# Destination blocks at half groups of 64 units: 496 gathers a fold, each folded as two 64-row halves

**Profiler page.** The page is one execution under the profiler, slowest core; times in us unless marked ns, Lnnn a source line. Parts: engine busy times, 40 slices in busy tenths (PEclk is TensorE's granted clock), DMA queues, the critical chain, the costliest instruction groups (busy, mean ns, idle before and its releaser), DMA issues.

```text
span 9564.5 us, 215672 instructions
## 1 busy us (share of the span) xinstructions
PE 7558.0 (79%) x45189; PEld 6293.9 (66%) x45190; DVE 5735.8 (60%) x18774; ACT 3500.4 (37%) x11044; POOL 4966.0 (52%) x5138
## 2 busy tenths in 40 slices
PE   3788888887466777767699698888898886898887
PEld 2555555555255555555599688776788775888777
DVE  5777777776744444444488645665445666545666
ACT  4555555554122222222211443000343000447994
POOL 2777777776077777777700002775001775004773
PEclk6555555555755555555599899997799998999997
DMA  3555555545022222222277587556487556786554
GB/s 104 148 151 152 153 150 152 153 135 73 21 66 66 65 66 65 66 65 66 62 232 230 173 257 227 157 156 99 145 258 230 157 158 106 222 258 202 157 157 78
DMA packets 916778, 1347.54 MB, mean 141 GB/s; under 512 B 236099, under 2 KB 728861, under 8 KB 916607
## 3 DMA queue, kind: packets, MB, share of 16 engines
q1 hardware_dynamic: 592816, 754.91, 26.2%
q0 software_dynamic: 238880, 579.40, 24.4%
q10 hardware_dynamic: 85040, 12.78, 0.7%
HBM read 810.68 MB, written 535.77 MB: 141 GB/s over the span
## 4 chain that ended last, share of the span: by engine, by line
DMA 29%; issue 24%; POOL 16%; PE 15%; DVE 8%; ACT 3%; DVEq 3%; SPq 1%; POOLq 1%; ACTq 0%
DMA units_dram<-G 13%; PE banks L882 10%; POOL rows_dram L629 10%; DMA BIG<-units_dram,idx_u 8%; DMA G<-table,idx_st 6%; POOL G L568 4%; POOL BIG L577 3%; ACT G L1138 2%; DVE AGG L1322 2%; DVE Z L1345 1%; DVEq L1306 1%; PE banks L899 1%; DMA rows_dram<-H,idx_st 1%; DVE CT L1634 1%; DVE prod L1354 1%
## 5 line engine op out<-in xcount | busy, mean ns | idle before, releaser
L577 POOL DMA_INDIRECT BIG<-units_dram,idx_u x1632 | 1611.8, 988 | 2768.2 <-issue 2619.8
L629 POOL DMA_INDIRECT rows_dram<-H,idx_st x1664 | 1629.3, 979 | 514.6 <-issue 488.9
L568 POOL DMA_INDIRECT G<-table,idx_st x1664 | 1595.6, 959 | 547.4 <-issue 383.7
L882 PE MATMUL banks<-BIG,CT 128*128 128x96 f32 x8704 | 1211.8, 287 | 172.9 <-DVE CT L1634 94.3
L882 PE MATMUL banks<-BIG,S 128*128 128x96 f32 x8704 | 1201.8, 286 | 171.9 <-DVE S L1634 95.5
L882 PEld LDWEIGHTS banks<-BIG,CT 128*128 128x128 f32 x8704 | 1078.3, 197 | 293.0 <-DVE CT L1634 228.0
L882 PEld LDWEIGHTS banks<-BIG,S 128*128 128x128 f32 x8704 | 1076.4, 197 | 281.3 <-DVE S L1634 211.5
L1138 ACT ACTIVATE G<-banks 128x384 f32<-128x384 f32 x1632 | 798.6, 490 | 879.7 <-DMA units_dram<-G 737.5
L707 PE MATMUL banks<-WE,CT 32*128 32x192 f32 x3328 | 791.7, 597 | 392.5 <-DVE Z L1345 368.8
L1634 DVE TENSOR_TENSOR CT<-iota_row,BIG 128x512 f32<-128x512 f32 x1088 | 751.5, 691 | 478.2 <-DMA BIG<-units_dram,idx_u 401.2
L1634 DVE TENSOR_TENSOR S<-iota_row,BIG 128x512 f32<-128x512 f32 x1088 | 750.9, 690 | 377.4 <-DMA BIG<-units_dram,idx_u 342.3
(11 more groups left out here) (287 smaller groups left out, 11633.7 us busy)
## 6 DMA issues: line engine op xcount, KB each, us to landing
units_dram<-G SPq DMA_DIRECT2D x1632, 192.0 KB, 3.2
rows_dram<-blank SPq DMA_DIRECT2D x182, 600.0 KB
BIG<-rows_dram SPq DMA_DIRECT2D x272, 400.0 KB, 3.7
Z<-src_dram SPq DMA_DIRECT2D x306, 256.0 KB, 4.1
BIG<-dst_dram SPq DMA_DIRECT2D x416, 128.0 KB, 3.1
CT<-in_eaT SPq DMA_DIRECT2D x1664, 16.0 KB
G<-table,idx_st POOLq DMA_INDIRECT x1664
rows_dram<-H,idx_st POOLq DMA_INDIRECT x1664, 2.4
```

The lines of the kernel that those rows point to most:

```text
L568: return pool.indirect_dma_start(out=G[:, u, 0:width], out_offset=None, in_=src_table, in_offset=bass.IndirectOffsetOnAxis(ap=idx_st[:, u: ...
L577: pool.indirect_dma_start(out=RD[:, r % DR_SLOTS, :], out_offset=None, in_=units_dram, in_offset=bass.IndirectOffsetOnAxis(ap=idx_u[:, par ...
L629: pool.indirect_dma_start(out=rows_dram, out_offset=bass.IndirectOffsetOnAxis(ap=idx_st[:, u:u + 1], axis=0), in_=MSG[:, u, :], in_offset= ...
L882: last = mm(PS[r % 4][:, 0:F], HOT[r % 4][:, u, :], rows[u], start=(u == 0), stop=(u == UNIT - 1))
```

**Starting point.**

| what | value |
|---|---|
| time, median of 3 runs | 9562.35 us (9559.39 to 9572.4) |
| the profiled execution's own time | 9566.28 us |
| its span in the trace | 9564.5 us |
| busy share of the span: PE, DVE, POOL, ACT | 79%, 60%, 52%, 37% |
| chain of waits: DMA, issue, POOL, PE, DVE | 29%, 24%, 16%, 15%, 8% |

**Task.**

```python
x, src, dst            # (12500, 96) f32; 200000 edges: src, dst in 0..12499, sorted by dst
edge_index = stack([src, dst])
x = _layernorm(x + gated_mlp(x, edge_index, edge_attr_32))   # layer 0: sum over edges into dst
x = _layernorm(x + segment_sum(edge_weight[:, None] * x[dst], src))   # layer 1: sums into src
# layer 2: two graph convolutions; a self loop joins every node
#   conv(h, W, b) = segment_sum((h @ W)[src] * dinv[src] * dinv[dst], dst) + b
x = _layernorm(x + batch_norm_and_convs(x, edge_index))
# layer 3: agg = segment_sum(x[src] * edge_weight[:, None], dst)
x = _layernorm(x + concatenate([x, agg], -1) @ mlp_w.T + mlp_b)
```

**Change tried.** In the destination order a block now begins at any half group, 64 units. The program's bound on the number of gathers of a fold falls from 544 to 496; the first fold, in source order, stays at 544. The two halves of a gather can belong to two blocks: each half has its own matmuls over 64 rows, its own bank and its own add. The index stage looks up a block for each half.

```diff
+HUNITS = UNITS // 2
+DGROUPS = 496
+DROUNDS = DGROUPS // FR
...
-            for k in range(2):
-                part = slice(k * LISTED // 2, (k + 1) * LISTED // 2)
-                mm(PS[4 + k][0:1, 0:LISTED // 2], ones[0:NREAL, 0:1], GC2[:, part], start=True, stop=True)
+            for k in range(3):
+                part = slice(k * HLISTED // 3, (k + 1) * HLISTED // 3)
+                mm(PS[4 + k][0:1, 0:HLISTED // 3], ones[0:NREAL, 0:1], GC2[:, part], start=True, stop=True)
...
                 for j in range(PAIR_GROUPS):
-                    last = mm(PS[6][:, j:j + 1], CMP[:, j, :], DEL[:, ds(d[j], 1)], start=True, stop=True)
+                    for h in range(2):
+                        last = mm(PS[6][:, j:j + 1], CMP[:, j, h, :], DEL[:, ds(d[2 * j + h], 1)], start=(h == 0), stop=(h == 1))
...
+            def fold_halves(n, i, r):
+                pe.wait_ge(fold_hot, i * FR + (folded(n) + r + 1))
+                pe.wait_ge(fold_added, i * (2 * FR) + (added(n) + 2 * r - 2))
+                for u in range(UNIT):
+                    for h in range(2):
+                        own = slice(HUNITS * h, HUNITS * h + HUNITS)
+                        last = mm(PS[2 * (r % 4) + h][:, 0:F], HOT[r % 4][own, u, :], RD[own, r % DR_SLOTS, u * F:(u + 1) * F], start=(u == 0), stop=(u == UNIT - 1))
+                last.then_inc(fold_sum, 1)
...
             def agg_pass(p):
-                with pe.Fori(0, SROUNDS) as i:
+                with pe.Fori(0, DROUNDS) as i:
                     for r in range(FR):
                         if WEIGHTED[p]:
                             pe.wait_ge(weighted, i * FR + r + 1)
-                        fold_group(p - 1, i, r, [RD[:, r % DR_SLOTS, u * F:(u + 1) * F] for u in range(UNIT)])
+                        fold_halves(p - 1, i, r)
...
                 for j in range(PAIR_GROUPS):
-                    last = v.tensor_scalar(CMP[:, j, :], iota_row[0:RANKS, :], VST[:, ds(d[j], 1)], STEP[0:RANKS, ds(i * PAIR_GROUPS + j, 1)],
-                                           ALU.subtract, ALU.is_ge)
+                    for h in range(2):
+                        own = slice(HUNITS * h, HUNITS * h + HUNITS)
+                        last = v.tensor_scalar(CMP[:, j, h, own], iota_row[0:RANKS, own], VST[:, ds(d[2 * j + h], 1)], STEP[0:RANKS, ds(i * PAIR_GROUPS + j, 1)],
+                                               ALU.subtract, ALU.is_ge)
...
+            def half_adds(n, i, r, b):
+
+                dve.wait_ge(fold_sum, i * FR + (folded(n) + r + FR + 1))
+                for h in range(2):
+                    dve.wait_ge(fold_added, i * (2 * FR) + (added(n) + 2 * r + h + 4))
+                    sums = AGG[:, ds(b[2 * (r % 4) + h], 1), 0:F].rearrange("p b f -> p (b f)")
+                    v.tensor_tensor(sums, sums, PS[2 * (r % 4) + h][:, 0:F], ALU.add).then_inc(fold_added, 1)
...
+                def adds(i, r, b):
+                    if n:
+                        if r % 4 == 0:
+                            b = fold_blocks(dhalf_row, i * (2 * FR) + 2 * r)
+                        half_adds(n, i, r, b)
```

More of the change, by code:

```diff
@@ L57 @@
 LISTED = PAIR_GROUPS * PAIRS
-assert SGROUPS % FR == 0 and SGROUPS % 8 == 0 and LISTED >= SGROUPS and FILLS * FILL_ROWS == SROWS and PAIRS % 2 == 0 and QUART <= P
+HLISTED = 2 * LISTED
+assert ((E + (UNIT - 1) * NREAL * NREAL) // UNIT + (HUNITS - 1) * NREAL) // HUNITS <= 2 * DGROUPS and DGROUPS % FR == 0 and LISTED >= DGROUPS
+assert SGROUPS % FR == 0 and SGROUPS % 8 == 0 and HLISTED % 3 == 0 and FILLS * FILL_ROWS == SROWS and PAIRS % 2 == 0 and QUART <= P
 STAGES = HALVES + 2
@@ L96, in build @@
         MD = sb("MD", [P, 3, TCOL])
-        tile_row = sb("tile_row", [1, 2 * TILES], i32)
+        tile_row = sb("tile_row", [1, TILES + SGROUPS + HLISTED], i32)
         G = sb("G", [P, 8, 2 * F])
@@ L191, in build @@
         DEL = prodf[0:RANKS, RANKS:2 * RANKS]
-        CMP = Zf[0:RANKS, 512:512 + PAIR_GROUPS * P].rearrange("p (j e) -> p j e", e=P)
+        CMP = Zf[0:RANKS, 512:512 + 2 * PAIR_GROUPS * P].rearrange("p (j h e) -> p j h e", h=2, e=P)
         MT = blank[:, 0:4 * 4 * 2 * UNIT].rearrange("p (q r k) -> p q r k", q=4, r=4)
@@ L224, in build @@
         UI = [big(TBL + (6 + k) * NREAL, NREAL, (NREAL,), i32) for k in range(2)]
-        GI = big(0, P, (LISTED,), i32)
-        GC = big(LISTED, NREAL, (SGROUPS,))
-        GC2 = big(LISTED + SGROUPS, NREAL, (LISTED,))
+        GI = big(0, P, (HLISTED,), i32)
+        GC = big(HLISTED, NREAL, (SGROUPS,))
+        GC2 = big(HLISTED + SGROUPS, NREAL, (HLISTED,))
+        assert 2 * HLISTED + SGROUPS <= 2 * TILES
         VT = 2 * TILES + 16
@@ L236, in build @@
         group_row = tile_row[0:1, TILES:TILES + SGROUPS]
-        dgroup_row = tile_row[0:1, TILES + SGROUPS:TILES + SGROUPS + LISTED]
+        dhalf_row = tile_row[0:1, TILES + SGROUPS:TILES + SGROUPS + HLISTED]
         pm_dst = BIG[:, 0:TPM].bitcast(i32)
@@ L404, in listed, with folded, added @@
             return SGROUPS * (p - 2)
+        def folded(n):
+            return SGROUPS * min(n, 1) + DGROUPS * max(n - 1, 0)
+        def added(n):
+            return SGROUPS * min(n, 1) + 2 * DGROUPS * max(n - 1, 0)
         AGG_PARTS = {2: GROUPS, 3: GROUPS + CHUNKS, 4: 2 * GROUPS + CHUNKS}
@@ L441, in _ @@
             sp.wait_ge(s_trow, 16)
-            sp.dma_start(tile_row[0:1, :], tile_dram.rearrange("(o c) p -> o (c p)", o=1)).then_inc(s_trow, 16)
+            sp.dma_start(tile_row[0:1, 0:2 * TILES], tile_dram.rearrange("(o c) p -> o (c p)", o=1)).then_inc(s_trow, 16)
             sp.wait_ge(s_trow, 32)
@@ L572, in round_ @@
                 def round_(i, par):
-                    pool.wait_ge(idx_units, i + (SROUNDS * (p - 2) + 1))
+                    pool.wait_ge(idx_units, i + (DROUNDS * (p - 2) + 1))
                     for r in range(FR):
-                        pool.wait_ge(fold_sum, i * FR + (listed(p) + SGROUPS + r + 1 + FR - DR_SLOTS))
+                        pool.wait_ge(fold_sum, i * FR + (folded(p - 1) + r + 1 + FR - DR_SLOTS))
                         pool.nop(nofuse=True)
@@ L578, in round_ @@
                                                 in_offset=bass.IndirectOffsetOnAxis(ap=idx_u[:, par, r:r + 1], axis=0)).then_inc(s_gd[r % DR_SLOTS], 16)
-                with pool.Fori(0, SROUNDS // 2) as k:
+                with pool.Fori(0, DROUNDS // 2) as k:
                     round_(k * 2, 0)
                     round_(k * 2 + 1, 1)
+                if DROUNDS % 2:
+                    round_(DROUNDS - 1, 0)
             def stage_scaled(k):
@@ L613, in _ @@
             pool.wait_ge(pos_base, 1)
-            pool.iota(GI, pattern=[[1, LISTED]], base=0, channel_multiplier=0).then_inc(steps_ready, 1)
+            pool.iota(GI, pattern=[[1, HLISTED]], base=0, channel_multiplier=0).then_inc(steps_ready, 1)
             pool.wait_ge(pass_done, 1)
@@ L859, in unit_index @@
                 _, d = nc.values_load_multi_w_load_instructions(
-                    dgroup_row[0:1, ds(i * PAIR_GROUPS, PAIR_GROUPS)], engines=[mybir.EngineType.PE], min_val=0, max_val=NREAL,
+                    dhalf_row[0:1, ds(i * (2 * PAIR_GROUPS), 2 * PAIR_GROUPS)], engines=[mybir.EngineType.PE], min_val=0, max_val=NREAL,
                     skip_runtime_bounds_check_because="a group's block is a count over NREAL blocks")
@@ L876, in _, with fold_group @@
                     messages(i, 1, b)
-            def fold_group(n, i, r, rows):
-                pe.wait_ge(fold_hot, i * FR + (SGROUPS * n + r + 1))
-                pe.wait_ge(fold_added, i * FR + (SGROUPS * n + r + 1))
+            def fold_group(i, r, rows):
+                pe.wait_ge(fold_hot, i * FR + (r + 1))
+                pe.wait_ge(fold_added, i * FR + (r + 1))
                 for u in range(UNIT):
@@ L883, in fold_group @@
                 last.then_inc(fold_sum, 1)
+            def fold_halves(n, i, r):
[6 more added lines that the diff above has]
+                last.then_inc(fold_sum, 1)
             with pe.Fori(0, SROUNDS) as i:
                 for r in range(FR):
-                    fold_group(0, i, r, [RB[:, r, u, 0:F] for u in range(UNIT)])
+                    fold_group(i, r, [RB[:, r, u, 0:F] for u in range(UNIT)])
                     if r % 4 == 3:
@@ L1141, in stage @@
                 def stage(i, par):
-                    act.wait_ge(fold_sum, i * FR + (SGROUPS * (p - 1)))
+                    act.wait_ge(fold_sum, i * FR + folded(p - 1))
                     act_fn(idx_u[:, par, :], DU_I[:, ds(i * FR, FR)], ACT.Copy).then_inc(idx_units, 1)
@@ L1148, in weigh @@
                             stage(i + 1, 1 - par)
-                        act.wait_ge(s_gd[r], i * 16 + 16 * (SROUNDS * (p - 2) + 1))
+                        act.wait_ge(s_gd[r], i * 16 + 16 * (DROUNDS * (p - 2) + 1))
                         for u in range(UNIT):
@@ L1155, in unit_pass @@
                 if not WEIGHTED[p]:
-                    with act.Fori(0, SROUNDS // 2) as k:
```

(63 more changed lines are left out.)

**Effect.** The edit saved 1.6% of the run time.

| what | before | after |
|---|---|---|
| time, median of 4 runs | 9567.38 us (9559.39 to 9574.21) | 9417.9 us (9395.53 to 9433.2) |
| the profiled execution's own time | 9566.28 us | 9414.18 us |
| its span in the trace | 9564.5 us | 9412.4 us |

The ratio is 0.9842, 95% interval 0.982 to 0.9864: 150 us faster. The forecast's sum had 183 us less in the folds and a few more for larger tables.

The account below looks back on a forecast made before the run. The prediction took GpSimd's gathers, one each 1.27 us, to pace the three destination folds. 3 x 48 x 1.27 = 183 us less, with a few us for larger tables, gave 9385 us, range 9355 to 9480 us.

Parts of the forecast that it names:

- 183 us less in the folds: Three destination folds: 48 gathers fewer in each, at 1.27 us a gather, save 183 us.
- larger tables: Tables of the changed kernel: their larger size costs a few us.
- the 64-row matmuls of the two halves overlap: TensorE in the destination folds: twice the matmuls, of 64 rows, alternate between upper and lower partitions and should overlap.
- about 0.9 us a gather and a little fill: TensorE in the destination folds: its time with overlapping halves, under the gathers' 1.27 us.
- the 10140 us: Destination folds, strongest slower case: halves run one behind the other, TensorE needs 1.78 us a gather; slower had chance 0.12.
- the doubled lookups in the message stage: Message stage: index lookups double, but scatters pace at 1.29 us each and the other engines have room.
- the pace of a gather stays: Destination folds: gathers keep 1.27 us each, as VectorE with a second add needs 1.1 to 1.2 us.
- the milder miss: Destination folds: VectorE passes 1.27 us; at 1.35 us a gather 60 us of the gain remain; no chance of its own.

**Why the prediction was right, and which terms it mis-sized.**

**What was right.** The forecast was 9385 us, faster, with 183 us saved in the folds; the kernel got 150 us faster, 9567.4 to 9417.9 us (ratio 0.9842, 0.982 to 0.9864). The main cause is the one named: 48 gathers fewer in each of three folds that GpSimd paced. With these 48 left out and nothing halved the kernel before fell by 189 us, to 9372.93; with the halves kept and the count put back to 544 the changed kernel took 9592.04 us, 30 us more than before. So the count gains and the halves cost a little; the two measured apart add up to -159 us.

**TensorE.** The forecast let the 64-row matmuls of the two halves overlap. They do: 1244 records in 100 us with TensorE busy for 88, against 627 and 86 before. The Trainium skill, "TensorEngine Tiling (Array Packing)", Key Properties, says that different tiles can load weights and multiply in parallel; the trace agrees, with 0.07 us of busy time a record in place of 0.14. The forecast's size for it, about 0.9 us a gather and a little fill, was low: TensorE was busy for 1.13 us a gather (350.41 us for 309), but for 1.11 in the kernel before too, so the error cost nothing. With the halves one behind the other the kernel took 10282.63 us in its one run, near the 10140 us that the prediction priced for that order. That is chance: the prediction priced a lost overlap, but the records still overlapped, and the granted clock was 0.50 in those folds against 1.00.

**Message stage and tables.** The forecast put a few us on larger tables and nothing on the doubled lookups in the message stage. That stage's scatters ran from 2642.2 to 4778.1 us before and from 2657.4 to 4787.4 us after, 6 us less, and the first destination fold begins 7 us later. In the run with fewer gathers alone, whose tables are as before, the scatters also begin late, at 2657.9 us, and over all the traces that fold's first add lies between 5905.8 and 5942.3 us. So a cost of this size does not stand out in single traces, and none is shown.

**The mis-sized term that cost time.** The prediction held that the pace of a gather stays, since VectorE, with a second add and twice the reads of block numbers, needs 1.1 to 1.2 us, under the gathers' 1.27. This step failed, by a little: VectorE's sequence takes 1.17 us back to back, but with its stops 20.74 us for 16 gathers, 1.296 us each. The stops are where the program reads block numbers, at every fourth gather in place of every eighth, and where its loop turns; that they are these reads rests on their place, as no run took the reads away alone. It is the milder miss that the prediction named, at 1.296 us in place of its 1.35. VectorE no longer waits for gathered rows, the chain of waits in the fold has neither GpSimd nor DMA on it, and the pace slipped from 1.278 to 1.294 us. For 440 filled gathers (counted from the edge lists; 488 before) and three folds that is 21 us, most of the 26 by which the folds' gain of 157 us falls short of 183. Without the second add the changed kernel's ratio to the kernel before was 0.9789 in place of 0.9842, about 50 us less, at 1.266 us a gather.

**The gathers' own length, which the prediction took as given.** A gather that starts while a one-hot runs waits for its end: 69 of 371 did in a stretch of the changed kernel, 56 of 375 before. The one-hot has two inputs in SBUF, the add one in SBUF and one in PSUM, and only one-hots hold a gather. With the counting row of the one-hots (`iota_row`, with which they compare the destinations) moved to PSUM the kernel before got 36 us faster (ratio 0.9965, 0.9953 to 0.9978), and gathers under a one-hot took 0.957 us like all others. With the same edit (and two pairs of banks in place of four) the changed kernel took 9347.26 us, a ratio to the kernel before of 0.9786 in place of 0.9842; VectorE kept its pace there, 1.290 us, but GpSimd ran up to 15 gathers ahead in place of 7.5, and each fold was 14 to 16 us shorter. Most of that goes with the slow unfilled gathers at its end (padding of the list up to its bound, without units): they filled the DMA engines from 554 us after the first add, in place of 567. The Trainium skill, "SBUF — State Buffer", in its summary of rules for kernel authors, says that where a VectorE operation has two SBUF inputs and a GpSimd operation reads SBUF, the second to issue waits until the first has finished. For gathers that start under a one-hot the traces agree: a held gather lasts longer by what the one-hot has left 0.125 us after the gather's start. The other way round they show no such wait: in the changed kernel's folds no one-hot took more than 0.77 us (median 0.685), although gathers of 0.957 us were running beside them.

**What to carry to other kernels.**

Where one engine issues gathers at a fixed pace, price a change by the number of gathers, but count for the next engine its stops at register reads and loop turns too: with them VectorE took 1.296 us a gather here, not 1.17, and that is over the pace of 1.27. Then look at what lengthens a single instruction: the spread of the gathers' durations in the timeline, set against what VectorE was doing, showed holds that no list of waits shows. Moving one operand of the one-hot from SBUF to PSUM freed GpSimd here at no cost to VectorE (0.69 us a one-hot before and after).

**What the runs showed of the hardware.**

TensorE's granted clock went with the order of the 64-row matmuls: alternating halves ran at 1.00 in the filled part of the folds, the same work half by half at 0.50, although TensorE was busy all the time in the second case. The half-by-half order ran once, with three folds; the reason stays open.

The unfilled gathers at the end of each list, 56 in both kernels, are slower than filled ones. In this stretch of the kernel before they take the DMA engines whole (0.65, then 1.01) at 113 GB/s in place of 157:

```profile
6500.00:6520.00 20.00, 17.36 (x128) 15.06 (x127) 13.22 (x31) 0.22 (x1) 15.33 (x16) 1.00 0.60 157
6520.00:6540.00 20.00, 16.67 (x123) 14.46 (x121) 12.41 (x30) 0.21 (x1) 15.23 (x16) 1.00 0.65 147
6540.00:6560.00 20.00, 18.63 (x87) 17.53 (x86) 9.44 (x22) 0.22 (x1) 15.52 (x15) 0.57 1.01 113
```

87 matmul records in 20 us are 11 groups, 1.8 us each. The granted clock fell to 0.57 there too, but in the changed kernel with the counting row in PSUM the DMA engines were just as full (1.01, at 119 to 121 GB/s, 6470 to 6500 us) with the clock still at 1.00, so the fall of the clock is not what fills them. Their list entries are clamped to the spare rows behind the units; whether that is the cause was not tried.
